# The last batch of an attention stage in halves of its queries, with the first half's tail beside the second half

### What is the reference?

```python
xb = 2.0 * jnp.pi * xyz[..., None] * freq_bands               # 6 bands
h = einsum('bnf,of->bno', concat([sin(xb), cos(xb)]).reshape(b, n, -1), W)   # 3456 features -> 192

q, k, v = (h @ w_qkv.T + b_qkv) by heads
attn = softmax(q @ k.T * 16 ** -0.5)
h = layernorm(h + (attn @ v) @ w_proj.T + b_proj)

logits = h @ gate_w.T
top_p, top_i = top_k(softmax(logits), 2)
w = top_p / sum(top_p)
pos = (cumsum(one_hot(flat_e), axis=0) - 1)[flat_e]           # place in the expert's buffer, over all tokens in order
keep = pos < cap                                              # cap = 1280
buf[flat_e * cap + pos] = token rows                          # scattered
z = 2 * buf; z = z * rsqrt(mean(z * z) + 1e-6) * norm_w
y = buf + (silu(z @ w1.T) * (z @ w3.T)) @ w2.T                # per expert
out = layernorm(h + sum over the two experts of w * keep * y)
```

### What does the change do?

The last batch gets code of its own on all five engines.

- The first pass takes the first 256 queries of all heads ahead of the others (`LAST_A`), and the maxima are set down for all 12 heads of one half of the queries instead of for some heads of all queries. 16 units go to the two pair buffers as before; the last 8 are made head by head, 16 half units that alternate between the two banks of `raw`.
- The second pass has still 12 groups, each of four heads, 256 keys and 256 queries: six for the first half of the queries, then six for the second. Each exponential covers 1024 columns as before; matmuls of the scores and of the values cover 256 columns instead of 512, and are twice as many.
- The tail of batch 7 is made once for each half (`last_tail(7, 0)`, `last_tail(7, 1)`), each step with two tiles instead of four. The first half's normalisations, projection, residual, spread, layer norm, transposes and logits stand between the second half's groups in the orders of TensorE and VectorE, and its scatter of 4 times 128 rows comes ahead of the second half's. Batch 6's tail stays beside the second pass.
- The rows' squares and scaling, and the exponential of the picks' odds, move from VectorE and GpSimd to ScalarE; the weights of the picks to VectorE (with `reciprocal` in the place of a power). The gap of the two logits is taken ahead of the picks' indices.
- GpSimd issues 12 of the transfers that ScalarE issued, and stores the weighted rows of batches 6 and 7 itself, behind the last scatter. The experts' loads no longer stand behind these stores; the first accumulating store of the experts waits for them (`h1_begun`).

The core of the diff (the steps of `last_tail` that are not shown are those of `tail`, with `tiles` in the place of all four tiles):

```diff
+LAST_A = ([(j, t) for j in (0, 1, 2, 4, 3, 5) for t in (0, 1)] + [(j, t) for j in (0, 1, 2, 4, 3, 5) for t in (2, 3)])
+FIRST_HALF, ON_PAIRS = 12, 16
+HALVES_A = [(k, s) for k in range(ON_PAIRS, A_UNITS) for s in range(2)]
...
-RESIDUAL_AT = 7
-LATE_A = {0: (None, 19), 1: (20, 21), 2: (22, 23)}
-LATE_ROWS_LAST = 3
-LATE_TAIL = {6: 1, 8: 2, 10: 3}
...
+RESIDUAL_AT = 6
+HALVES_AT = {0: ((2, 3), (4, 5)), 1: ((6, 7), (8, 9)), 2: ((10, 11), (12, 13)), 3: ((14, 15), ())}
+LATE_ROWS_LAST = 4
+LATE_TAIL = {6: ("turned", 6), 7: ("logits", 6), 8: ("projected", 7, 0), 9: ("placed", 6), 10: ("turned", 7, 0),
+             11: ("logits", 7, 0)}
...
+                for s in range(2):
+                    cols = slice(hf * QCOLS, (hf + 1) * QCOLS)
+                    sp.dma_start(qx[64 * s + ROW_AT:64 * s + ROW_AT + 1, :, cols].bitcast(F32),
+                                 mrow[hf][s * PAIRS:(s + 1) * PAIRS, cols].bitcast(F32)).then_inc(mrow_spread[hf], 16)
             sp.wait_ge(feat_free, BATCHES * SLOTS_F + RING_F)
...
-            save_h1(BATCHES - 1)
...
+                def weighted():
+                    dve.wait_ge(odds_in, half[1] + 1)
+                    dve.wait_ge(z_free, j + 1)
+                    step(nc.vector.tensor_scalar(total_last[:, tiles], odds_last[:, tiles], 1.0, None, ALU.add))
+                    after_step()
+                    step(nc.vector.reciprocal(total_last[:, tiles], total_last[:, tiles]))
+                    after_step()
+                    nc.vector.tensor_copy(z[:, tiles, 0, WEIGHT_AT], total_last[:, tiles])
+                    nc.vector.tensor_tensor(z[:, tiles, 1, WEIGHT_AT], odds_last[:, tiles], total_last[:, tiles],
...
+            def last_normalise(hf, q):
...
+                dve.sem_inc(alone, 1)
+                nc.vector.stream_shuffle(den[:, cols], osb[:, q, cols], [16 + m % 16 for m in range(32)]).then_inc(norm_step, 1)
+                dve.wait_ge(norm_step, LAST * NORM_STEPS + 2 * x + 1)
+                nc.vector.reciprocal(den[:, cols], den[:, cols]).then_inc(norm_step, 1)
+                dve.wait_ge(norm_step, LAST * NORM_STEPS + 2 * x + 2)
+                nc.vector.tensor_tensor(osb[:, q, cols], osb[:, q, cols], den[:, cols], ALU.mult).then_inc(onorm_in, 1)
+                dve.wait_ge(onorm_in, LAST * QUADS + x + 1)
...
             def last_attention():
...
+                residual, spreads, normed, turned, picked, placed, named, _, _ = last_tail(LAST - 1)
                 normalise(LAST - 1, QUADS - 1)
                 for g, two, _ in twos(LAST):
-                    for kind, u in two:
+                    for kind, k in two:
                         if kind == "a":
-                            at = unit(LAST, ("a", u))
-                            maximum(u, filled_up(dve, LAST, at), left[place(LAST, at)[0]])
+                            at = unit(LAST, ("a", k))
+                            most(k, filled_up(dve, LAST, at)[:, :, :], (0, 1), left[place(LAST, at)[0]])
                     if g == RESIDUAL_AT:
                         residual()
-                for u in range(16, A_UNITS):
-                    maximum(u, third_filled(dve, third_use("a", u)), third_left)
+                for k, s in HALVES_A:
+                    third_filled(dve, "a", k, s)
+                    most(k, raw[:, s:s + 1, :], (s,), third_left)
                 spreads()
                 dve.wait_ge(mlate_full, LAST + 1)
-                nc.vector.tensor_copy(mrow[1][0:2 * (PAIRS - EARLY), :], psM[0:2 * (PAIRS - EARLY), :]).then_inc(mlate_in, 1)
+                nc.vector.tensor_copy(mrow[1][0:2 * PAIRS, QCOLS:SEQ], psM[0:2 * PAIRS, QCOLS:SEQ]).then_inc(mlate_in, 1)
+                last_normalise(0, 0)
                 normed()
-                lengths()
+                last_normalise(0, 1)
                 turned()
-                normalise(LAST, 0)
-                scaled()
+                last_normalise(0, 2)
                 picked()
-                normalise(LAST, 1)
+                residual0, spreads0, normed0, turned0, picked0, placed0, named0, _, weighted0 = last_tail(LAST, 0)
+                residual0()
+                spreads0()
+                named()
                 placed()
-                normalise(LAST, QUADS - 1)
-                residual, spreads, normed, turned, scaled, picked, placed, _ = tail(LAST, LAST)
-                for part in (residual, spreads, normed, turned, scaled, picked, placed):
-                    part()
+                last_normalise(1, 0)
+                normed0()
+                last_normalise(1, 1)
+                turned0()
+                last_normalise(1, 2)
+                picked0()
+                residual1, spreads1, normed1, _, picked1, placed1, _, lengths1, weighted1 = last_tail(LAST, 1)
+                residual1()
+                spreads1()
+                placed0()
+                normed1()
+                lengths1()
+                named0()
+                weighted0()
+                picked1()
+                placed1()
+                weighted1()
...
+            def last_attention():
...
+                for n in range(NPV):
+                    act.wait_ge(pr_free, LAST * NPV + n + 1)
+                    for s in range(2):
+                        u = b_unit(LAST, n, s)
+                        p = filled_up(act, LAST, u)
+                        nc.scalar.activation(pr[:, n % 2, 2 * s:2 * s + 2, :], p[:, :, :], ACT.Exp,
+                                             scale=HD ** -0.5).then_inc(left[place(LAST, u)[0]], 1)
+                    if n % 2 == 0 and n > 0:
+                        if n == 2:
+                            third_filled(act, "projected", LAST - 1)
+                        leave(n // 2 - 1)
+                    if n == 7:
+                        act.wait_ge(h1_in, LAST)
+                        squares_of(h1, 0, TILES)
+                    if n == 9:
+                        act.wait_ge(doubled, 1)
+                        act.wait_ge(z_free, LAST)
+                        scaled(h1, 0, TILES)
...
+                for x in range(2):
+                    tiles = slice(x * QTILES, (x + 1) * QTILES)
+                    act.wait_ge(gap_in, LAST + x + 1)
+                    nc.scalar.activation(odds_last[:, tiles], gap_last[:, tiles], ACT.Exp).then_inc(odds_in, 1)
+                    if x == 0:
+                        third_filled(act, "turned", LAST, 1)
+                        nc.scalar.activation(h1T[:, :, QCOLS:SEQ], pair[0][0:HALF, 0, :].rearrange("p (k n) -> p k n", k=2),
+                                             ACT.Copy).then_inc(turn_left, 1)
+                        act.wait_ge(z_free, LAST + 1)
+                    act.wait_ge(doubled, x + 2)
+                    scaled(h1_last, x * QTILES, QTILES)
             act.dma_start(fb[:, :], fband).then_inc(fband_in, 16)
...
+                def halves(some):
+                    for x in some:
+                        k, s = HALVES_A[x]
+                        if x < 2:
+                            third_emptied_by(pe, "projected", LAST - 1)
+                        else:
+                            third_emptied_by(pe, "a", *HALVES_A[x - 2])
+                        scores(k, s, raw[:, s, :]).then_inc(third_full, 1)
...
+                def weigh(n):
+                    x, tp = n // 2, n % 2
+                    has_left(pe, LAST, b_unit(LAST, n))
+                    has_left(pe, LAST, b_unit(LAST, n, 1))
+                    if tp == 0:
+                        pe.wait_ge(osb_in, LAST * QUADS + x)
+                    for s in range(2):
+                        for m in range(2):
+                            for jj in range(2):
+                                o = 2 * jj + m
+                                last = nc.tensor.matmul(
+                                    side[32 * o:32 * o + 32, 0, 0:QCOLS],
+                                    v[:, 2 * tp + s, 4 * (x % QUADS) + o, :], pr[:, n % 2, 2 * s + m, jj * QCOLS:(jj + 1) * QCOLS],
+                                    start=(tp == 0 and s == 0), stop=(tp == 1 and s == 1), skip_group_check=True)
+                    last.then_inc(pr_free, 1)
+                def group(n):
+                    hf, q, tp = n // (2 * QUADS), n // 2 % QUADS, n % 2
+                    if n == 2 * QUADS:
+                        pe.wait_ge(mrow_spread[1], 32 * BATCHES)
+                    for s in range(2):
+                        t = 2 * tp + s
+                        p = pair_free(LAST, b_unit(LAST, n, s))
+                        for jj in range(2):
+                            for m in range(2):
+                                at = slice(64 * m, 64 * m + ROW_AT + 1)
+                                last = nc.tensor.matmul(p[:, m, jj * QCOLS:(jj + 1) * QCOLS], kx[at, 2 * q + jj, t * P:(t + 1) * P],
+                                                        qx[at, 2 * q + jj, hf * QCOLS:(hf + 1) * QCOLS], start=True, stop=True)
...
+                def project(*half):
```

(185 more changed lines are left out.)

315 lines of the change are left out of this document (251 added, 64 removed).

### What did one profiled run look like?

How to read it: one execution, slowest core, us unless ns; L and a number is a source line. 1 busy time by engine, 2 the same in 40 slices (tenths; PEclk the granted TensorE clock), 3 DMA queues, 4 the chain that set the end, 5 groups by cost and what they waited for, 6 DMA issues and landing times.

```text
span 1455.6 us, 23781 instructions
## 1 busy us (share of the span) xinstructions
PE 1310.3 (90%) x8352; PEld 1082.9 (74%) x8352; DVE 914.2 (63%) x1579; ACT 801.8 (55%) x1197; POOL 279.1 (19%) x294
## 2 busy tenths in 40 slices
PE   7989999999999999999999999997845999999990
PEld 7978848866884887588578758853335999999990
DVE  7436645854874586387458637738753777777763
ACT  6536466357446555654755565452613666666654
POOL 0000000130030014002100400210142444344433
PEclk9989989999999999999999999998866999999995
DMA  7722012012111201210120111012105544555336
GB/s 260 216 40 40 23 23 59 1 45 55 36 41 29 52 12 44 49 41 10 58 52 15 44 47 30 10 37 54 56 33 178 107 101 88 113 109 115 62 43 184
DMA packets 85617, 95.01 MB, mean 65 GB/s; under 512 B 24050, under 2 KB 68722, under 8 KB 84531
## 3 DMA queue, kind: packets, MB, share of 16 engines
q1 hardware_dynamic: 69906, 78.95, 19.5%
q0 software_dynamic: 14592, 14.23, 6.3%
q10 hardware_dynamic: 1056, 1.00, 0.3%
HBM read 46.21 MB, written 28.85 MB: 52 GB/s over the span
## 4 chain that ended last, share of the span: by engine, by line
PE 72%; DVE 12%; ACT 7%; issue 5%; DMA 2%; SPq 1%; POOL 1%; DVEq 0%; ACTq 0%; POOLq 0%
PE tokacc L977 31%; PE psG L1407 13%; PE side L1121 5%; PE psY L1417 4%; ACT pr L919 4%; PE pair L1084 3%; PE pair L1134 3%; PE tokacc L1056 3%; DVE mx L700 3%; PE psY L1421 2%; DVE den L556 2%; PE psT L1392 2%; PE pair L1016 2%; DVE early L509 2%; PE pair L1071 1%
## 5 line engine op out<-in xcount | busy, mean ns | idle before, releaser
L977 PE MATMUL tokacc<-wk,early 128*128 128x192 f32 x3456 | 598.4, 331 | 12.0 <-ACT early L846 10.5
L977 PEld LDWEIGHTS tokacc<-wk,early 128*128 128x128 f32 x3456 | 561.8, 191 | 48.7 <-issue 34.9
L700 DVE TENSOR_REDUCE mx<-pair 128x2 f32<-128x1024 f32 x168 | 198.1, 1219 | 69.3 <-PE pair L1084 66.0
L919 ACT ACTIVATE pr<-pair 128x1024 f32<-128x1024 f32 x192 | 184.5, 1041 | 79.3 <-PE pair L1134 79.2
L835 ACT ACTIVATE early<-early,fb 128x1024 int32<-128x1024 f32 x96 | 109.8, 1144 | 164.9 <-PE tokacc L977 164.8
L509 DVE SCALAR_TENSOR_TENSOR early<-early,fb 128x1024 f32<-128x1024 f32 x96 | 122.8, 1280 | 115.4 <-ACT early L835 114.8
L1407 PE MATMUL psG<-zz,w13h 128*128 128x256 f32 x960 | 170.2, 285 | 0.0
L1643 POOL DMA_INDIRECT token_sums<-ysb,zin x80 | 129.1, 1614 | 192.9 <-DVE ysb L1562 156.1
L846 ACT ACTIVATE early<-early 128x1024 f32<-128x1024 f32 x112 | 113.6, 1014 | 61.0 <-DVE early L526 61.0
L1407 PEld LDWEIGHTS psG<-zz,w13h 128*128 128x128 f32 x960 | 137.7, 191 | 0.0
L1407 PE MATMUL psG<-zz,w13l 128*128 128x256 f32 x640 | 128.9, 283 | 0.0
(11 more groups left out here) (156 smaller groups left out, 1545.7 us busy)
## 6 DMA issues: line engine op xcount, KB each, us to landing
early<-in_x SPq DMA_DIRECT2D x16, 512.0 KB, 3.7
slot_rows<-pr SPq DMA_DIRECT2D x4, 1940.0 KB, 21.4
zin<-slot_rows SPq DMA_DIRECT2D x40, 194.0 KB, 2.5
early<-in_w SPq DMA_DIRECT2D x4, 1536.0 KB, 6.9
w13r<-in_w SPq DMA_DIRECT2D x4, 1536.0 KB, 7.1
wk<-in_wtok SPq DMA_DIRECT2D x9, 576.0 KB, 9.6
qx<-high SPq DMA_DIRECT2D x160, 32.0 KB, 2.0
kx<-high SPq DMA_DIRECT2D x160, 32.0 KB, 2.0
```

The costliest lines, as they stand in the source:

```text
L700: nc.vector.tensor_reduce(mx[x][:, t, k:k + n + 1:n], p[:, :, :], AX.X, ALU.max, negate=True).then_inc(left[place(i, unit(i, ("a", u)))[0] ...
L919: nc.scalar.activation(pr[:, n % 2, 2 * j:2 * j + 2, :], p[:, :, :], ACT.Exp, scale=HD ** -0.5).then_inc(left[place(i, u)[0]], 1)
L977: last = nc.tensor.matmul(tokacc[:, t, 0:D], feat[:, slot % RING_F, m * SEQ + t * P:m * SEQ + (t + 1) * P], wk[:, kt, :], start=(slot == 0 ...
```

### How long did it take before?

| | us |
|---|---|
| median of three runs | 1458.91 |
| lowest and highest | 1456.76, 1460.0 |
| the profiled execution, its own time | 1457.96 |
| its span in the profile | 1455.6 |
| PE busy | 1310.3 (90%) |
| PE weight load busy | 1082.9 (74%) |
| DVE busy | 914.2 (63%) |
| ACT busy | 801.8 (55%) |
| POOL busy | 279.1 (19%) |

### What was expected?

The serial tail behind the second pass and the VectorE feeding it were taken as the bound. Savings of 18.8 us, less about 4 and about 1 us, gave 14 us net: 1458.9 to 1445 us, range 1437 to 1453.

### Did it help?

Change in run time: -0.32%.

The changed kernel takes 1451.3 us in the median of 20 runs (1446.88 to 1455.45), and the kernel before 1455.65 us in 20 runs beside it (1448.76 to 1460.0). The ratio is 0.9968, with a 95% interval of 0.9956 to 0.998: faster, by 4.4 us between the medians and not by the 14 us that were forecast.

What follows compares the result with a forecast made beforehand.

Steps and rivals of the forecast that it cites:

- serial tail: Steps from the projection to the experts' first load, 40.3 us, each waiting for the last; with the last reciprocal, 18.8 us less.
- 5 us given back: Losses set against the saving: second pass ending about 4 us later, second half's scatter queueing about 1 us.
- the second half's scatter queueing behind the first's: In the tail: the second half's scatter was to wait behind the first half's, costing about 1 us.
- The projection: First step of the tail, 6.73 us, to fall by 3.4 us with two tiles a step instead of four.
- the logits: Tail step of 3.57 us, to fall by 1.8 us with two tiles instead of four.
- the reciprocal: VectorE's reciprocal in the last normalisation, 3.35 us, to halve and save 1.7 us.
- the picks: Picks, places and odds from the logits' end to the first scatter, 7.4 us, estimated to fall by 1.5 us.
- the scatters: Eight scatters spanning 10.1 us in the tail; four were to remain, 5.1 us less.
- the stored rows: Stores between last scatter and experts' first load, 3.4 us; 2 us off, since the rows must still land.
- the second pass would end about 4 us later: First half's tail in nearly full VectorE's order, and TensorE waiting for norm and transposes, to delay the end about 4 us.
- strongest way to a slower kernel: TensorE's waits stall the second half's groups in turn; last normalisation over 20 us later, about 1463 us; slower: chance 0.05.
- VectorE for nearly full: VectorE, 8.92 of 10 us busy just before the tail, taken as almost full where the first half's tail was to stand.

### Why was the prediction right in its direction and wrong in its size?

The forecast was 1445 us, with a range of 1437 to 1453: 14 us faster, as 18.8 us off the serial tail less 5 us given back. The measured time of 1451.3 us lies within the range, but that shows little: the forecast was counted from a median of 1458.9 us in three runs, and 20 runs of the same kernel have 1455.65. The gain is 4.4 us, a third of the forecast.

**The tail: right in its sum.** It was argued that with two tiles a step instead of four the steps behind the second pass would shorten by 18.8 us together, and that 1 us would go to the second half's scatter queueing behind the first's. From the end of the last weighing to the experts' first load the traces have 46.7 us before (1057.6 to 1104.3) and 28.3 us after (1070.0 to 1098.3), 18.4 us less, where 17.8 were forecast net. The projection went from 6.7 to 3.9 us, the logits from 3.6 to 1.9, the reciprocal from 3.35 to 1.75. Small misses cancel in the sum: the stretch from the last weighing to the projection lost 3.0 us and not only the 1.7 of its reciprocal, the projection, the picks, the scatters and the stored rows fell short by up to 0.6 us each, and the queueing didn't come about (GpSimd stood idle for 1.5 us ahead of the second half's scatters, until VectorE had their weights).

**The second pass: the step that failed.** It was said that TensorE would have to wait in its own order for the first half's norm and transposes, and that the second pass would end about 4 us later for it. The 4 us were put down without a working. The wait is the one that was found; its size was not. Against the start of the last batch the last weighing ended 14.9 us later (67.7 before, 82.7 after). All of it lies in the last five of the twelve groups, 14.6 us before and 30.2 us after; up to there the changed kernel was ahead by 0.6 us. What was taken as one wait was a ring of four: TensorE stood 3.6 us for the layer norm and 2.9 us for the copy of the transposes, and as the weighings that VectorE's normalisations needed stood behind these waits in TensorE's order, VectorE stood 3.7 and 6.1 us for the weighings' results. The forecast had named this as its strongest way to a slower kernel, groups that stall one after another so that the last normalisation comes over 20 us later; it came, at 12.0 us (74.0 before, 86.0 after). The estimate had also taken VectorE for nearly full in this stretch. It was 90% busy there before, but its 15.8 us of work filled only half of the stretch after: the two engines took turns.

**The main cause, shown.** The expected gain was lost in the order of the instructions, not in their number or cost. With only VectorE's order changed, so that the first half's layer norm stands ahead of the second half's first normalisation and the copy of its transposes ahead of the second one, the kernel took 1438.3 us (0.9903 of the time before, 0.9874 to 0.9933): the last five groups fell from 30.2 to 19.4 us. With only TensorE's order changed, the transposes and logits behind the last weighing, it took 1443.06 us (0.9923, 0.9899 to 0.9947), and the five groups 20.0 us. So 10 to 11 us of the lost 14.9 are the ring's, by two independent ways of breaking it. That halving the columns made the second pass slow by itself isn't the main cause: both kernels kept all matmuls of 256 columns, and at the full clock a weighing in 16 of them took 1.07 us, as it had in 8 of 512 columns. Without the ring, by VectorE's order, the last weighing ends 4.1 us later than before (71.8 and 67.7), and the gain is about 14 us by the ratio, as was forecast for the change itself. That agreement is partly luck: what is left of the delay is mostly the first half's work between the groups, where the forecast had put waits.

**The clock: a part of what the ring costs.** In the five groups the granted clock was 0.66 of full where it had been 0.88. The weighing behind the first wait took 1.94 us and not 1.07, at the lower of the two levels (0.50, 1.2 GHz); the group just ahead of the wait had run at the full one (1.00). The Trainium skill, in "TensorE: Matmul & The Clock Gate", section "HAM oscillation — how this bites in real kernels", describes a loop in which each piece of matmuls is shorter than the wait for its data, and TensorE starts every piece at the lower clock. The trace agrees in part: the matmuls behind the first wait start at the lower clock, but TensorE had worked for 13.0 us without a pause ahead of that wait of 3.6 us, and behind it the clock stayed at 0.50 to the end of the last weighing.

What the ring cost is divided by TensorE's own time. With VectorE's order changed the same 176 matmuls took 17.0 us and not 22.6, and TensorE idled for 2.4 us of the five groups and not for 7.6: of the 10.8 us that came back, 5.2 are waits and 5.6 are matmuls that ran faster, with the mean clock at 0.91. Winning back the clock alone succeeded in part and gave little time. With five matmuls that nobody reads put into the two waits, it rose to 0.79 and the weighing behind the first wait fell to 1.07 us; the two behind the second still took 3.64 us, the five groups fell by 1.3 us only, and the kernel took 1448.58 us (0.9967, 0.9944 to 0.9989), no different from the change. What filling at the full clock throughout would give, with the waits left, isn't shown.

**What stays.** Even without the ring the five groups take 19.4 us and not 14.6, since the first half's projection, transposes and logits are work between the groups (2.4, 0.6 and 1.1 us on TensorE with VectorE's order changed). That its projection could be hidden by moving it from group 8 to group 10 was expected and did not hold: together with the reordered TensorE it took 1444.91 us, and the last weighing ended 2.2 us later than with the transposes and logits moved alone. Why group 8 follows group 7 by 5.6 to 6 us in every changed kernel was not tried; in the trace the logits of batch 6 (2.06 us, after 1.1 us of waiting) and a weighing of 1.94 us stand between them. In the kernel before these logits stand one group later, and it has 1.8 us from group 7 to 8 and 4.1 from 8 to 9.

**Ahead of the groups.** The maxima by halves of the queries let the second pass begin 4.1 us sooner (28.7 instead of 32.8 us from the last batch's start), which no term of the sum had. The first seven groups gave 3.5 us of this back (23.7 us from the first exponential to that of group 7, 20.3 before), with the clock at 0.73 there and 0.86 before. The two belong together: 14 of the first pass's matmuls now stand behind the first exponential, where 10 stood before. This was read from the traces and not tried.

### What carries over to other kernels?

When a tail is set among the groups of a loop, write the orders of both engines side by side and follow the waits around: where engine A stands for a result that engine B makes behind something that A makes later, the two engines take turns (here 6.5 us of waiting on TensorE and 9.8 on VectorE). Put the short step that another engine stands for ahead of the long step that can wait (here a norm of 0.67 us and a copy of 0.69 us, each ahead of a normalisation of 2.7 us; together they were worth 11.9 us up to the experts' first load), and be wary of an engine's busy share: it tells what the engine did in the old order, not what it will wait for in the new one. The Trainium skill, in "Perfetto Trace Analysis", section "Optimizing Scalar/DVE Operations", has the neighbouring hint, that an engine which isn't saturated but makes bubbles on others may be helped by breaking up its instructions; here VectorE was such an engine (15.8 of 30.2 us busy), and changing the order of its instructions was enough.

### What did the hardware show?

A stretch in which TensorE was busy for 22.6 of 30.2 us ran at a mean granted clock of 0.66, and one with 17.0 of 19.4 us at 0.91: with the same 176 matmuls, and with waits of 3.6 and 2.9 us or of 0.7, the matmuls behind the waits took longer as well (a weighing 1.07 or 1.94 us, eight logit matmuls 1.06 or 1.88 us). Filling the two waits with five matmuls brought the mean clock from 0.66 to 0.79 and the stretch from 30.2 to 28.9 us only, as VectorE still waited 8.4 us for results of the same ring.
